# Stack transfers reordered and held, scores issued ahead in the third group, and a mask product over 128 rows in an eight-core transformer kernel

## The chip, the cores and the metric

The kernel runs on all 8 cores of one Trainium2 chip. Time is the device time of one execution in microseconds (us), that of the slowest core. Lower is better.

## What is computed

A decoder block (L0) is followed by a cross-attention layer (L1), both over the same 77-row context. Cut to what matters here:

```python
q, k, v = x @ q_w + q_b, x @ k_w + k_b, x @ v_w + v_b          # 16 heads of 32
x = layernorm(x + attention(q, k, v, mask_SxS) @ o_w + o_b)     # 2048 keys, masked
x = layernorm(x + attention(x @ cq_w + .., ctx @ ck_w + .., ctx @ cv_w + ..) @ co_w + co_b)
x = layernorm(x + relu(x @ lin1_w + lin1_b) @ lin2_w + lin2_b)  # 2048 hidden
s = einsum('bqhd,bkhd->bhqk', x @ Wq + bq, ctx @ Wk + bk) / 8   # L1: 16 heads of 64, 77 keys
s = where(mask_Bx77[:, None, None, :] == 0, -inf, s)
out = layernorm(softmax(s) @ (ctx @ Wv + bv) @ Wo + bo + x)
```

Everything is float32. x is 2 x 2048 x 512.

## The kernel before

Each core has 512 of the 4096 rows of x, as 4 tiles of 128. A float32 product is three fp32r products (`product`, lines 131 to 135): each operand is split into a high and a low half, and low x high, high x low and high x high are added in PSUM. Weights come in units of 1 MB (128 x 4 x 512) through a ring of two raw buffers (`Ring`), are rounded to the high half by ScalarE (line 203) or VectorE (line 201), and VectorE or GpSimd takes the rest (line 211).

**Self-attention.** The mask lets a query see only the last keys, so that the kernel works on a window of 384 keys. It first makes all queries and keys of the window. The heads are then regrouped by transfers from SBUF to SBUF into four "stacks" j = 0 to 3, each with four heads: on partitions 0 to 95 the high, high and low parts of the queries (`sync_q`, three DMAs of 256 KB) against the high, low and high parts of the keys (`sync_k`, three DMAs of 192 KB), on partition 96 a row of ones against the window's mask (`sync_bias`, 6 KB), and on partition 97 minus the row maxima of the scores against ones. All of these are issued by SyncE (SP), in the order written in the block at the end of the file.

TensorE works in the order of `attention_order()`, one list for all engines:
- value products, with the first pairs among them: a "near" pair (line 793) is two 128 x 384 score products of a stack, whose maxima VectorE takes (line 926). There are 32 pairs, 8 for each stack. Pairs 0 to 11 come ahead of the first score; the others go two for every three scores, so that pair 16, the first of stack 2, comes behind score 6 and pair 24, the first of stack 3, behind score 18.
- "rows" j (line 802) turns the maxima of stack j; ScalarE copies them and sends them by a DMA of 8 KB on its own queue to partition 97 (lines 882 and 890). Semaphore `rows_in[j]` counts its landing. Rows 0 come ahead of the first score, rows 1, 2 and 3 behind scores 7, 19 and 31.
- 48 scores (line 808), 12 for each stack; ScalarE takes the exponential of each (line 868). Scores 12, 24 and 36 wait for `rows_in` 1, 2 and 3. For scores 0 to 35 two PSUM banks are used in turn, so that a score waits for the exponential of the last but one; from score 36 (`AHEAD`) four more are made at once and six banks are used.
- weighing, sums of the weights, turning and spreading them (lines 819, 836, 844 and 850) for the group before.

In SP's order stack 2 follows stack 1 at once, stack 3 waits for `rows_in[0]`, and behind it come the units "o" and "cq" and, when all stacks have landed, the blocks of the large mask (1 MB each), which VectorE looks at to see whether the window is right.

**The rest.** The output product, three layer norms (each: VectorE lines 1171 to 1178, GpSimd's power on line 1190, VectorE line 1185, TensorE's turn on line 1198), the first cross-attention (no mask), the feed-forward part, and the second cross-attention. `Cross.tensor` makes 16 score groups (4 tiles x 4). In the second one a score group is masked by one product more, ahead of the others in the same bank (line 1391): a row of 128 ones against a row of 4 x 77 values that are 0 or a large negative number. The row is made by `vector_mask` (line 1355) from the context mask, and today VectorE does that ahead of the rests of the units lin1_2 to q1_0.

```python
pe.matmul(out[:, 0:4 * CTX], self.one_row[:, :],
          self.mask_row[:, :, :].rearrange("p h n -> p (h n)"), start=True, stop=False)
```

Of the kernel before, what the change touches and what calls it, by code (L numbers as in the profile page):

```python
# [70 lines left out]
VERDICT_BANK = 2  # L71
AHEAD, SCORE_BANKS = 36, (5, 4, 0, 1, 2, 3)

# [190 lines left out]


def attention_order():

# [17 lines left out]
    for s in range(SLOTS):  # L285
        if s < AHEAD:
            yield "score", s
        elif s == AHEAD:
            for first in range(s, s + 5):
                yield "score", first  # L290
        elif s + 4 < SLOTS:
            yield "score", s + 4
        j, r = divmod(s, WT * KC)
        pair = EARLY + s // 3 * 2 + s % 3
        if s % 3 < 2 and pair < PAIRS:
            yield "near", pair
        if r == 7 and j < JH - 1:
            yield "rows", j + 1
        if j > 0:
            if r == 3:  # L300
                yield "weigh", (j - 1, 2)
                yield "sum", (j - 1, 0)
                yield "sum", (j - 1, 1)
            if r == 7:
                yield "turn", j - 1
            if r == 10:
                yield "spread", j - 1
        if r == 11:
            yield "weigh", (j, 0)
            yield "weigh", (j, 1)  # L310
# [950 lines left out]
class Cross:  # L1261


    def __init__(self, k, setup, name, heads, hd, context, before, tail, q_units, o_units, q_kb, at, kd_kb, sc_kb,
# [21 lines left out]
        if self.masked:  # L1286
            self.one_row = k.at("one_row", mask_kb, [1, P], F32R)
            self.mask_i = k.at("context_mask", mask_kb + 0.5, [1, CTX], I32)
            self.mask_row = k.at("mask_row", mask_kb + 0.8125, [1, 4, CTX], F32R)
            self.mask_in, self.mask_made = k.sem("context_mask_in"), k.sem("mask_row_made")  # L1290
# [31 lines left out]
    def gpsimd_zero(self, pool):  # L1322
        for h in self.kd:
            pool.memset(h[:, :, :].bitcast(F32), 0.0).then_inc(self.zeroed, 1)
        if self.masked:
            pool.memset(self.one_row[:, :].bitcast(F32), 1.0).then_inc(self.zeroed, 1)

    def blocks(self, h):
# [23 lines left out]
    def vector_mask(self, dve):  # L1352
        dve.wait_ge(self.mask_in, 16)
        for h in range(4):
            dve.tensor_scalar(self.mask_row[:, h, :], self.mask_i[:, :], 0.0, -BIG, ALU.is_equal,
                              ALU.mult).then_inc(self.mask_made, 1)
# [23 lines left out]
    def tensor(self, pe):  # L1380
        k, banks, name = self.k, self.k.banks, self.name
        pe.wait_ge(self.kd_split, self.hg)
        if self.masked:
            pe.wait_ge(self.mask_made, 4)
            pe.wait_ge(self.zeroed, 3)
        for what, n in self.order():
# [258 lines left out]
def build(nc, a, out):  # L1645
    with ExitStack() as ctx:
# [99 lines left out]
        def vector_rest(dve):  # L1746
# [13 lines left out]
            c1.vector_v(dve)  # L1760
            second.vector_mask(dve)
            for name in ("lin1_2", "lin1_3", "lin2_0", "lin2_1", "lin2_2", "lin2_3", "q1_0"):
                ring.rest(dve, name)
            tail3.vector_all(dve)
            for o in range(second.ng):
# [8 lines left out]
        with nc.Block() as block:  # L1774

            @block.sync
            def _(sp):
# [11 lines left out]
                proj.evicted(sp, "q")  # L1789
                for j in range(2):  # L1790
                    proj.sync_q(sp, j)
                proj.evicted(sp, "k")
                proj.sync_k(sp, 0)
                proj.sync_bias(sp, 0)
                c0.sync(sp, "cv")
                sp.dma_start(c0.row[:, :], a["cv_b"].partition_broadcast(CTX)).then_inc(c0.row_in, 16)
# [3 lines left out]
                proj.sync_bias(sp, 2)  # L1800
                proj.sync_bias(sp, 3)
                for j in range(2, JH):
                    if j == JH - 1:

                        sp.wait_ge(att.rows_in[0], 16)
                    proj.sync_q(sp, j)
                    proj.sync_k(sp, j)
                ring.load(sp, "o")
                ring.load(sp, "cq")
                for j in range(JH):  # L1810
# [294 lines left out]
```

## Time and profile before

| | us |
|---|---|
| runs shown | 391.75, 393.09, 400.07; median 393.09 |
| the profiled execution | 391.76 |
| its span on the slowest core (6) | 390.0 |
| spans of the other cores | 379.6 to 389.2 |
| granted TensorE clock, mean by core | 0.959 to 0.974 |
| busy, core 6: TensorE, VectorE, ScalarE, GpSimd | 350.2, 222.9, 173.3, 168.5 |

The span runs from a core's first to its last instruction. The clock is given as a share of 2.4 GHz: 0.5 is 1.2 GHz. "PE" is TensorE's matmul, "PEld" its weight load, DVE is VectorE, ACT is ScalarE, POOL is GpSimd, SPq and ACTq are the instructions of SyncE and ScalarE that issue DMAs. A stretch in brackets is the idle time of the engine ahead of an instruction, with what ended it.

### The profile page before, as it was taken

How to read it: one execution, taken by the hardware profiler on the slowest of the kernel's cores; microseconds unless marked ns; L12 is line 12 of the kernel's file. 1: busy time of each engine (PE TensorE's matmuls, PEld its weight loads, DVE VectorE, ACT ScalarE, POOL GpSimd, SP SyncE). 2: the span in 40 equal slices, each digit the busy share in tenths (PEclk: the TensorE clock that was granted, in tenths of full speed). 3: DMA queues.
4: the chain of work that ended last, by engine and by line, in shares of the span. 5: the costliest groups of instructions: out<-in, count | busy, mean ns of one | idle time of the engine just before them, and what ended most of it. 6: DMA issues, size and time to landing. Idle time of an engine off the chain costs nothing.

```text
span 390.0 us, 5792 instructions; the slowest of 8 cores (379.6 to 390.0 us)
## 1 busy us (share of the span) xinstructions
PE 350.2 (90%) x2114; PEld 271.8 (70%) x2114; DVE 222.9 (57%) x393; ACT 173.3 (44%) x504; POOL 168.5 (43%) x154
## 2 busy tenths in 40 slices
PE   8998967888899499988899999899988899999993
PEld 7786744444337399966659888688867889877872
DVE  1574865264985873786765642611278534763465
ACT  3461015367563134977306767510223356665410
POOL 9400005056966553586136997500013914573112
PEclk9999989689899979999999999999999999999998
DMA  7998969942193004740032532333320300000001
GB/s 164 266 285 174 237 134 220 294 169 60 47 376 94 0 0 122 312 168 23 3 103 48 179 114 103 108 108 109 108 108 1 109 3 1 2 0 3 27 31 58
DMA packets 10262, 43.56 MB, mean 112 GB/s; under 512 B 1545, under 2 KB 1882, under 8 KB 6516
## 3 DMA queue, kind: packets, MB, share of 16 engines
q1 hardware_dynamic: 10100, 43.09, 36.7%
q8 instruction: 19, 0.31, 0.4%
q14 instruction: 15, 0.12, 0.1%
q10 hardware_dynamic: 128, 0.03, 0.0%
HBM read 36.51 MB, written 1.05 MB: 96 GB/s over the span
## 4 chain that ended last, share of the span: by engine, by line
PE 64%; DMA 10%; DVE 9%; ACT 5%; issue 5%; SPq 3%; POOL 2%; ACTq 0%; POOLq 0%; DVEq 0%
PE psum L133 15%; PE psum L135 14%; PE psum L134 14%; DMA weights_raw<-in_weights 5%; PE psum L819 3%; DMA q_stack<-most_row 3%; PE psum L1407 3%; PE psum L808 3%; PE psum L1426 3%; POOL rstd L1190 2%; PE psum L836 2%; DMA k_stack<-window_bias 2%; PE psum L701 2%; ACT weights L868 2%; PE psum L686 2%
## 5 line engine op out<-in xcount | busy, mean ns | idle before, releaser
L211 DVE TENSOR_TENSOR weights_lo<-weights_raw,weights_hi 128x512 fp32r<-128x512 f32 x40 | 36.2, 960 | 50.8 <-ACT weights_hi L203 50.8
L133 PE MATMUL psum<-x_t_hi,weights_lo 128*128 128x256 f32 (+1 forms) x176 | 57.6, 327 | 0.0
L135 PE MATMUL psum<-x_t_hi,weights_hi 128*128 128x256 f32 (+1 forms) x176 | 55.7, 317 | 0.0
L134 PE MATMUL psum<-x_t_lo,weights_hi 128*128 128x256 f32 (+1 forms) x176 | 55.6, 316 | 0.0
L1190 POOL TENSOR_TENSOR rstd<-var_eps,minus_half 128x1 f32<-128x1 f32 x16 | 15.7, 980 | 89.1 <-DVE var_eps L1177 85.8
L211 POOL TENSOR_TENSOR weights_lo<-weights_raw,weights_hi 128x512 fp32r<-128x512 f32 x32 | 42.4, 1338 | 19.7 <-DVE weights_hi L201 13.4
L203 ACT ACTIVATE weights_hi<-weights_raw 128x512 fp32r<-128x512 f32 x56 | 31.8, 625 | 35.8 <-PE psum L135 29.8
L926 DVE TENSOR_REDUCE minus_most<-psum 128x2 f32<-128x768 f32 x32 | 30.1, 955 | 24.9 <-PE psum L793 24.4
L972 POOL TENSOR_TENSOR weights_added<-weights,weights 128x512 f32<-128x512 f32 x12 | 15.3, 1306 | 59.4 <-ACT weights L868 59.4
L868 ACT ACTIVATE weights<-psum 128x512 f32<-128x512 f32 x48 | 27.0, 605 | 26.9 <-PE psum L808 26.8
L134 PEld LDWEIGHTS psum<-x_t_lo,weights_hi 128*128 128x128 f32 x176 | 34.3, 195 | 2.1
L133 PEld LDWEIGHTS psum<-x_t_hi,weights_lo 128*128 128x128 f32 x176 | 34.1, 194 | 2.2
L135 PEld LDWEIGHTS psum<-x_t_hi,weights_hi 128*128 128x128 f32 x176 | 33.9, 193 | 2.4
L808 PE MATMUL psum<-q_stack,k_stack 98*128 98x512 f32 x48 | 21.3, 486 | 10.2 <-DMA q_stack<-most_row 6.3
L1477 ACT ACTIVATE second_weights<-psum,second_neg_max 128x77 f32<-128x77 f32 x64 | 19.9, 324 | 17.4 <-DVE second_neg_max L1513 17.4
L133 PE MATMUL psum<-weights_hi,hidden_lo 128*128 128x512 f32 x64 | 25.6, 401 | 1.4 <-ACT hidden_raw L1632 1.4
L1204 ACT ACTIVATE x_t_hi<-psum 128x512 fp32r<-128x512 f32 x12 | 7.2, 596 | 42.0 <-PE psum L1198 42.0
L135 PE MATMUL psum<-weights_hi,hidden_hi 128*128 128x512 f32 x64 | 25.4, 397 | 0.0
L134 PE MATMUL psum<-weights_lo,hidden_hi 128*128 128x512 f32 x64 | 25.3, 396 | 0.0
L808 PEld LDWEIGHTS psum<-q_stack,k_stack 98*128 98x128 f32 x48 | 9.8, 208 | 21.6 <-ACT weights L868 8.3
L1641 POOL TENSOR_TENSOR hidden_lo<-hidden_raw,hidden_hi 128x512 fp32r<-128x512 f32 x16 | 22.8, 1438 | 4.7 <-ACT hidden_raw L1632 4.7
L1477 ACT ACTIVATE cross_weights<-psum,cross_neg_max 128x77 f32<-128x77 f32 x64 | 19.9, 332 | 9.4 <-DVE cross_neg_max L1513 9.3
(169 smaller groups left out, 845.3 us busy)
## 6 DMA issues: line engine op xcount, KB each, us to landing
weights_raw<-in_weights SPq DMA_DIRECT2D x18, 1024.0 KB, 5.2
mask<-in_mask_blocks SPq DMA_DIRECT2D x4, 1024.0 KB, 13.7
q_stack<-query_chunks_hi SPq DMA_DIRECT2D x8, 256.0 KB
v_raw<-in_weights SPq DMA_DIRECT2D x2, 1024.0 KB, 9.7
k_stack<-key_chunks_hi SPq DMA_DIRECT2D x8, 192.0 KB
own_x_t<-in_x_t SPq DMA_DIRECT2D x4, 256.0 KB, 7.1
weights_raw<-in_weights SPq DMA_DIRECT2D x4, 256.0 KB, 7.6
weights_raw<-in_weights SPq DMA_DIRECT2D x2, 512.0 KB, 11.7
```

The source lines that it names most:

```text
L133: pe.matmul(out, w[1], x[0], start=first, stop=False)
L134: pe.matmul(out, w[0], x[1], start=False, stop=False)
L135: return pe.matmul(out, w[0], x[0], start=False, stop=last)
L203: eng.activation(hi, src, ACT.Copy).then_inc(self.hi_done[s % 2], 1)
L211: eng.tensor_tensor(self.halves[s % 2][1][:, c, :], self.raw[u % 2][:, c, :], self.halves[s % 2][0][:, c, :].bitcast(F32), ALU.subtract).t ...
L808: pe.matmul(out, proj.keys[0:ROWS, j, o, kt * P:(kt + 1) * P], proj.q[0:ROWS, j, o, :], start=True, stop=True).then_inc(banks.ready, 1)
L868: act.activation(self.weights[kt][:, o, :], banks.bank(f"s{n}"), ACT.Exp, scale=self.SCALE).then_inc(banks.read_of(f"s{n}"), 1)
L926: dve.tensor_reduce(self.most[j][:, 2 * r:2 * r + 2], banks.pair(f"n{n}")[:, :, 0:WIN], AX.X, ALU.max, negate=True).then_inc(banks.read_of ...
L972: pool.tensor_tensor(self.both[:, o, :], self.weights[0][:, o, :], self.weights[1][:, o, :], ALU.add).then_inc(self.added, 1)
L1190: pool.tensor_tensor(self.rstd[t][:, :], self.var_eps[t][:, :], self.setup.half[:, :], ALU.pow).then_inc(self.rstd_done, 1)
L1477: last = act.activation(self.sc[t % 2][:, g * 4 + h, :], banks.bank(f"{name}_s{n}")[:, h * CTX:(h + 1) * CTX], ACT.Exp, bias=self.neg[:, c ...
L1641: pool.tensor_tensor(self.h[1][:, o, :], self.raw[:, o % self.RING, :], self.h[0][:, o, :].bitcast(F32), ALU.subtract).then_inc(self.split, 1)
```

## The change

Four things are changed.

1. Scores: `AHEAD` is 31 instead of 36 and the banks' order is another. At score 31 four scores (31 to 34) are made at once, at score 32 the 35th, and none of the next group ahead of step 36; there five are made at once, as before.
2. Transfers: the query part of stack 1 goes behind the key part and mask row of stack 0. Stack 2 now waits for `rows_in[0]` too; "o" goes between stacks 2 and 3, "cq" behind stack 3.
3. The mask product has 128 rows: ones everywhere in the one operand, and in the other the mask in row 0 and zeros in rows 1 to 127, which GpSimd writes.
4. `vector_mask` goes behind the rests of seven weight units, directly ahead of the third layer norm.

```diff
-AHEAD, SCORE_BANKS = 36, (5, 4, 0, 1, 2, 3)
+AHEAD, SCORE_BANKS = 31, (4, 0, 1, 2, 3, 5)
+def scores_at(s):
+
+    last = JH * WT * KC
+    group = last - WT * KC
+    if s < AHEAD:
+        made = s, s + 1
+    elif s < group:
+        made = (s, s + 4) if s == AHEAD else (s + 3, s + 4)
+        made = min(made[0], group), min(made[1], group)
+    else:
+        made = (s, s + 5) if s == group else (s + 4, s + 5)
+        made = min(made[0], last), min(made[1], last)
+    for n in range(*made):
+        yield "score", n
...
-            self.one_row = k.at("one_row", mask_kb, [1, P], F32R)
+            self.one_row = k.at("one_row", mask_kb, [P, P], F32R)
...
-            self.mask_row = k.at("mask_row", mask_kb + 0.8125, [1, 4, CTX], F32R)
+            self.mask_row = k.at("mask_row", mask_kb + 0.8125, [P, 4, CTX], F32R)
...
+            pool.memset(self.mask_row[:, :, :].bitcast(F32), 0.0).then_inc(self.zeroed, 1)
...
         dve.wait_ge(self.mask_in, 16)
+        dve.wait_ge(self.zeroed, 4)
         for h in range(4):
-            dve.tensor_scalar(self.mask_row[:, h, :], self.mask_i[:, :], 0.0, -BIG, ALU.is_equal,
+            dve.tensor_scalar(self.mask_row[0:1, h, :], self.mask_i[:, :], 0.0, -BIG, ALU.is_equal,
...
-            second.vector_mask(dve)
             for name in ("lin1_2", "lin1_3", "lin2_0", "lin2_1", "lin2_2", "lin2_3", "q1_0"):
                 ring.rest(dve, name)
+            second.vector_mask(dve)
             tail3.vector_all(dve)
...
                 proj.evicted(sp, "q")
-                for j in range(2):
-                    proj.sync_q(sp, j)
+                proj.sync_q(sp, 0)
                 proj.evicted(sp, "k")
                 proj.sync_k(sp, 0)
                 proj.sync_bias(sp, 0)
+                proj.sync_q(sp, 1)
                 c0.sync(sp, "cv")
...
+                sp.wait_ge(att.rows_in[0], 16)
                 for j in range(2, JH):
-                    if j == JH - 1:
-
-                        sp.wait_ge(att.rows_in[0], 16)
                     proj.sync_q(sp, j)
                     proj.sync_k(sp, j)
-                ring.load(sp, "o")
-                ring.load(sp, "cq")
+                    ring.load(sp, ("o", "cq")[j - 2])
```

## Rows read from the trace of the kernel before

**Rows 1.** Spans and mean granted clock of two of the cores.

```profile
core 2: 389.1 us, clock 0.962
core 6: 390.0 us, clock 0.966
```

**Rows 2.** TensorE's waits, 38 to 125 us: total, times, longest.

```profile
PE psum L808 <- DMA q_stack<-most_row: 6.3, 2, 3.6
...
PE psum L793 <- DMA k_stack<-window_bias: 0.9, 2, 0.6
```

**Rows 3.** TensorE's longest wait, 312 to 380 us, in the second cross-attention.

```profile
PE psum L1426 <- DVE second_att_lo L1534: 0.4, 1, 0.4
```

**Rows 4.** Windows: length, then busy PE, PEld, DVE, ACT, POOL; clock, DMA share, GB/s.

```profile
69.00:77.00 8.00, 7.74 (x34) 3.60 (x34) 2.87 (x3) 3.21 (x6) 0.00 (x0) 0.57 1.02 290
...
305.00:380.00 75.00, 74.43 (x553) 62.45 (x552) 37.91 (x99) 38.80 (x165) 30.67 (x33) 1.00 0.06 23
```

**Rows 5.** Timeline of TensorE around one mask product: start, us, instruction.

```profile
326.68 0.28 PE L135 MATMUL psum<-x_t_hi,weights_hi 128*128 128x256 f32 x1
326.88 0.40 PE L1391 MATMUL psum<-mask_row,one_row 1*128 1x308 f32 x1
327.21 0.34 PE L133 MATMUL psum<-second_kd_hi,second_q_lo 128*128 128x154 f32 x1
327.39 0.27 PE L134 MATMUL psum<-second_kd_lo,second_q_hi 128*128 128x154 f32 x1
```

**Rows 6.** The same where the first cross-attention's scores, without a mask, begin.

```profile
145.23 0.28 PE L135 MATMUL psum<-x_t_hi,weights_hi 128*128 128x256 f32 x1
145.34 0.31 PE L133 MATMUL psum<-cross_kd_hi,cross_q_lo 128*128 128x308 f32 x1
145.49 0.30 PE L134 MATMUL psum<-cross_kd_lo,cross_q_hi 128*128 128x308 f32 x1
```

**Rows 7.** Timeline of SP's DMA issues, core 6.

```profile
27.66 2.57 SPq L518 DMA_DIRECT2D q_stack<-query_chunks_hi  x2
...
32.25 0.87 SPq L518 DMA_DIRECT2D k_stack<-key_chunks_hi  x1
...
55.64 1.14 SPq L518 DMA_DIRECT2D q_stack<-query_chunks_hi  x2
...
61.05 1.94 SPq L187 DMA_DIRECT2D weights_raw<-in_weights  x2
64.09 0.33 SPq L408 DMA_DIRECT2D mask<-in_mask_blocks  x1
```

**Rows 8.** First scores of groups 0, 1 and 2 on TensorE, core 6.

```profile
55.66 0.50 PE L808 MATMUL psum<-q_stack,k_stack 98*128 98x512 f32 x1 [3.55 <-DMA q_stack<-most_row]
...
69.26 0.50 PE L808 MATMUL psum<-q_stack,k_stack 98*128 98x512 f32 x1 [2.77 <-DMA q_stack<-most_row]
...
87.94 0.50 PE L808 MATMUL psum<-q_stack,k_stack 98*128 98x512 f32 x1
```

**Rows 9.** First score of group 0 on core 2.

```profile
53.95 0.50 PE L808 MATMUL psum<-q_stack,k_stack 98*128 98x512 f32 x1 [0.77 <-DMA q_stack<-most_row]
```

**Rows 10.** Core 6, q_stack: landing times of the four maxima rows.

```profile
DMA to landing us min/median/max: 1.8/3.2/6.9
```

**Rows 11.** Timeline of ScalarE, core 6: the second and third maxima rows are sent.

```profile
62.34 0.51 ACTq L890 DMA_DIRECT2D q_stack<-most_row  x1
...
81.76 0.53 ACTq L890 DMA_DIRECT2D q_stack<-most_row  x1
```

**Rows 12.** Group 2, core 6: TensorE ahead of score 34.

```profile
99.28 0.50 PE L808 MATMUL psum<-q_stack,k_stack 98*128 98x512 f32 x1 [0.90 <-ACT weights L868]
```

**Rows 13.** VectorE, core 6: the spread of group 1, and the third layer norm's first step.

```profile
97.45 0.97 DVE L935 COPY inverse_spread<-inverse_sums 128x512 f32<-128x512 f32 x1
...
287.15 0.69 DVE L1171 TENSOR_TENSOR stream<-psum,stream 128x512 f32<-128x512 f32 x1
```

**Rows 14.** Tile mask_row, core 6: durations in ns, min/median/max, first and last start.

```profile
L1355 DVE TENSOR_SCALAR mask_row<-context_mask x4: 180/1297/1321, 208.9 to 211.5; 1x77 fp32r<-1x77 int32 x4
```

More of the change, by code:

```diff
@@ L285, in attention_order @@
     for s in range(SLOTS):
[L286 to L292, printed above, removed]
+        yield from scores_at(s)
         j, r = divmod(s, WT * KC)
@@ L1384, in tensor @@
             pe.wait_ge(self.mask_made, 4)
-            pe.wait_ge(self.zeroed, 3)
+            pe.wait_ge(self.zeroed, 4)
         for what, n in self.order():
```

## The prediction

> **What bounds the kernel now.** First the cores side by side: cores 2 and 6 end within 1 us of each other [rows 1], so a gain counts only if the slowest cores all have it. Then TensorE by stages. The reader is to see two different kernels. From 305 us on TensorE is busy 74.43 of 75.00 us with its clock at the upper level [rows 4], and its longest wait is 0.4 us [rows 3]: a piece of matmul time that goes there is the kernel's time. In self-attention it waits for transfers: 6.3 us in two waits for a maxima row, 0.9 us for the last piece of a stack [rows 2]. There the other engines, the transfers and the order of the list decide. All sums below are made against the profiled execution, 391.76 us with a span of 390.0; the median of the runs shown is 393.09, 1.3 above it.
>
> **The mask product over 128 rows.** Today's product has one row on each side. In the timeline the matmul ahead of it starts at 326.68, the mask's at 326.88, the next at 327.21 and the one behind at 327.39 [rows 5]: 0.71 us from first to last. Its weight load is not slipped under the product before, nor the next load under it. Where scores begin without a mask, all operands have 128 rows: 0.11 us from the last query product (145.23) to the first score product (145.34), and 0.15 for that one of 308 columns (to 145.49) [rows 6]. A 128-row mask product has 308 columns too, and the 154-column one behind it takes the usual 0.11. So 0.11 + 0.15 + 0.11 = 0.37, and 0.34 us go. 16 such products: 5.4 us. Bounds: 0 (the time hangs on something else than the rows) to 5.4. TensorE has no waits there to swallow it, but a round of VectorE, ScalarE and GpSimd must now fit into a shorter step, and the waits that I see (0.4) would grow where four groups follow each other fast; I take 4.9.
>
> That a weight load costs the same at one row as at 128 is also what the Trainium skill says ("TensorE: Matmul & The Clock Gate", section LDWEIGHTS: the columns count, not the contraction rows), and the loads' own durations agree. By that rule alone the edit brings nothing and the sum would be 4.9 us higher; it is a rival below. Against it stands the gap on both sides of the load [rows 5].
>
> **What the mask costs elsewhere.** GpSimd writes 128 x 308 zeros and a 128-column instead of one-row strip of ones, between two hidden_lo operations whose readers come 20 us later: nothing on the path; without that cover it would be under 1 us. `vector_mask` moves ahead of the third layer norm. There VectorE's first step (287.15) follows the last rest with no idle time [rows 13], so four more operations in front push the whole chain. They last 180 to 1321 ns each [rows 14]; the long ones ran while GpSimd was working. At 287 GpSimd waits for VectorE, so I take the short one, 4 x 0.18 less some overlap, +0.6 us. Bounds 0 (the layer norm's input is late anyway) and 4 x 1.32 = 5.3. Taking them away from 208.9 brings nothing: VectorE waits there for ScalarE.
>
> **Stack order and the hold.** (a) The three query transfers of stack 1 (two take 2.57 us to issue [rows 7]) leave the time in which SP waits for the keys at 32.25, so the transfer engines are idle there and do the work later. Stack 0 lands up to 1.6 us earlier (my estimate: what is moved off from ahead of it), which is worth at most the wait of 0.9 - 0.6 = 0.3 us on core 6 [rows 2] and nothing on a core without it. Stack 1 and the context's weights behind it land later: bounds 0 and +2.6, taken +0.6, on top of a wait of 0.6.
>
> (b) With stack 2 held back, the first maxima row travels alone. Landing takes 1.8 us at best and 6.9 at worst [rows 10]. Core 6 waits 3.55 us ahead of score 0, of which 2.4 should go; core 2 waits only 0.77 [rows 8, 9], it has its row in time already. Gain: 0 to 2.4, over the slowest cores 0.5.
>
> (c) Stack 2 now starts when row 0 lands. Today stack 3 does that: issue from 55.64, the next thing behind its landing at 64.09 [rows 7], that is 8.4 us from row to stack. Pair 16 stands behind score 6, some 5.5 to 6 us behind score 0 (score 0 at 55.66, row 1 sent behind score 7 at 62.34 [rows 8, 11]). TensorE is in order, so it stands still 2.4 to 3 us at pair 16, and behind it score 7 and row 1 wait. Row 1 is sent some 10 us behind row 0's landing instead of 6.7. In return, "o" has nearly landed by then. Today row 1 takes 6.9 us to land since "o" and "cq", issued at 61.05, are ahead [rows 7, 10, 11]; now it has the rest of "o" in front, some 3.3 us. 10 + 3.3 = 13.3 against today's 69.26 - 55.66 = 13.6 [rows 8]: a draw, at clocks as today.
>
> The Trainium skill has it that a transfer engine takes turns between queue rows packet by packet ("DMA: Bandwidth & Descriptors", Queues, rings and completion order). By that a row on ScalarE's own queue would never wait for a whole 1 MB load. The 6.9 against 1.8 us [rows 10] speak against it.
>
> (d) Everything on SP's queue behind stack 2 comes one stack later: stack 3, "cq" and the mask blocks by 6 to 8 us. Stack 3 is needed at score 18, late enough. But the mask blocks now run when row 2 is sent at 81.76. Score 24 starts at 87.94 without a wait [rows 8, 11], so there are 6.2 us; a landing of 6.9 costs 0.7, one of 1.8 nothing. Taken over cores with less room, +0.9.
>
> Sum of (a) to (d): +0.3 - 0.5 - 0.3 + 0.9 = +0.4. Ends: -2.5 and, with the clock, +6 (rival 1).
>
> **Scores ahead in group 2.** Today score 34 waits 0.90 us for an exponential [rows 12], and scores 33 to 35 and the spread are strung along ScalarE. With scores 31 to 35 made at once, TensorE waits for one thing instead: the spread, which needs VectorE's copy, done at 97.45 + 0.97 = 98.42 [rows 13]. Today's score 34 is at 99.28, and it, the spread and score 35 take some 1.1 us (an estimate: two scores of 0.4 and four short turns), so that the weighing starts at 100.4. Now the spread is at 98.5 and the weighing 0.4 behind it, 1.5 us earlier. ScalarE gets score 36 earlier by the same, VectorE's looks at the mask move up with the divide. -1.5; bounds 0 and -2.3 (the whole stretch back to score 33's wait).
>
> **Sum.** -4.9 + 0.6 + 0.4 - 1.5 = -5.4: 391.76 - 5.4 = 386.4 us.
>
> **Rivals.**
> 1. *The hold costs more than the rest brings* (the slower side). Place: pair 16 and score 24. TensorE stands still for 2.4 us, and row 2 lands 0.7 us late. Idle time ahead of score 12 (2.77 us [rows 8]) is followed by a stretch at 0.57 of the clock, 1.2 GHz for most of it, with 7.74 us of matmul in 8 [rows 4]; one more such stretch costs (1 - 0.57) x 7.74 = 3.3 us. With core 2's zero gain at row 0: 2.4 + 0.7 + 3.3 = 6.4 instead of 0.4, so 392.4. It decides from 5.8 us on. For it: three slow cores run at the lower level already. Against: row 1 has less in front than today. Chance 0.12.
> 2. *The change does nothing where it should do most*: the mask product costs what it did. 386.4 + 4.9 = 391.3. For it: the equal load durations. Against: the gaps in rows 5. Chance 0.05.
> 3. *The mask's four operations run at 1.3 us each.* 386.4 + 5.3 - 0.6 = 391.1. Against: GpSimd has nothing to do there. Chance 0.05.
> 4. *The hold pays.* The slow cores keep 2.4 us at row 0 and one cold stretch of some 1.5 to 3.3 us goes, since the idle time ahead of score 0 shrinks from 3.55 to about 1 us. 386.4 - 2.4 + 0.5 - 1.6 = 382.9. For it: only the self-attention makes the cores differ. Against: the new stand at pair 16. Chance 0.20.
>
> **How the numbers follow.** Forecast 0.58, rivals 0.12, 0.05, 0.05 and 0.20. The forecast's own range is 384 to 389. The range over the cases, 382.0 to 391.0, holds rival 4 and touches rivals 2 and 3; it leaves out rival 1. A change of 2% of 393.09 is 7.9 us, about what a measurement of this kernel tells from none. Faster than 385.2 are most of rival 4 and a small part of the forecast: 0.25. Slower than 401 needs rival 1 twice over: 0.03. The rest, 0.72, is within 2%.
>
> **What would show it.** Mask products: 0.37 us from the matmul before to the second behind, 16 times; if it is still 0.71, rival 2. VectorE: four operations of 0.1 to 0.2 us at 287 and the first layer norm step right behind. Row 0 landing in about 1.9 us on every core. Pair 16 starting 8 to 8.5 us behind score 0, with TensorE idle 2 to 3 us before it; if it doesn't wait, (c) is wrong. Row 2 landing later than 1.8 us. The weighing of group 2 some 1 to 1.5 us closer behind row 3's sending. Wrong altogether if time moves in the feed-forward part, which nothing here touches.

## The result: 2.2% slower, and the profile after

The changed kernel took 400.94 us (median of four, 400.5 to 401.4), beside 395.18 for the kernel before on the same chip: a ratio of 1.0217 with a 95% interval of 1.0181 to 1.0253. The forecast was 386.4 with a range to 391.0, so it missed on the wrong side, and beyond rival 1 as well. The profiled execution took 400.5 us:

```profile
core: us from the first to the last instruction, mean granted TensorE clock
core 0: 397.8 us, clock 0.944
core 1: 392.2 us, clock 0.953
core 2: 386.4 us, clock 0.972
...
core 5: 398.6 us, clock 0.945
```

The next table is made of start times in the timelines (mean of eight cores unless cores are named): pair 0 to pair 8, the sending of a maxima row (its ACTq instruction) to the score that waits for it, and so on. The "join" is the first matmul of the output product, behind the self-attention. It tells at once where to look.

| us | pair 0 to 8 | row 0 sent to score 0 | to row 1 sent | to score 12 | to row 2 sent | to score 24 | row 3 sent to score 36 | to score 47 | to the join |
|---|---|---|---|---|---|---|---|---|---|
| before | 9.5 | 3.1 | 6.9 | 6.2 | 12.0 | 5.0 | 6.4 | 5.7 | 8.3 |
| after | 13.3 | 1.9 | 11.3 | 7.8 | 11.4 | 5.4 | 9.2 | 7.1 | 8.3 |
| after, cores 1, 2, 7 | 13.7 | 1.9 | 11.3 | 7.6 | 11.9 | 5.5 | 3.0 | 9.4 | 8.3 |
| after, cores 3, 5, 6 | 13.3 | 2.0 | 11.4 | 8.2 | 11.2 | 4.8 | 13.7 | 5.8 | 8.3 |

Two losses stand ahead of score 12. One behind row 3 hits only some cores (0 and 4 too, with 11.8 and 11.6). Behind the join the one change of more than 0.5 us is in the second cross-attention, from the first mask product to the last: 43.8 before, 39.6 after (39.4 on core 5). TensorE's waits on core 5, 38 to 125 us, answer to [rows 2]:

```profile
PE psum L860 <- DVE inverse_spread L945: 10.6, 2, 9.7
PE psum L818 <- DMA q_stack<-most_row: 5.3, 2, 4.5
PE psum L803 <- DMA k_stack<-key_chunks_hi: 3.4, 1, 3.4
PE psum L711 <- DMA cv_raw<-in_weights: 3.0, 1, 3.0
```

In [rows 2] there was a wait for a row and a small one for a stack. Here all four name something that the change moved. In TensorE's timeline (line numbers are 10 higher than before in this part) they are:

```profile
47.61 1.96 PE L711 MATMUL psum<-cv_raw,context_t 128*77 128x512 f32 x2 [2.97 <-DMA cv_raw<-in_weights]
...
55.36 0.50 PE L818 MATMUL psum<-q_stack,k_stack 98*128 98x512 f32 x1 [0.73 <-DMA q_stack<-most_row]
...
64.05 1.01 PE L803 MATMUL psum<-k_stack,q_stack 97*128 97x384 f32 x2 [3.45 <-DMA k_stack<-key_chunks_hi]
...
75.40 0.80 PE L818 MATMUL psum<-q_stack,k_stack 98*128 98x512 f32 x1 [4.53 <-DMA q_stack<-most_row]
```

Pair 16 is at 64.05, 8.7 us behind score 0. Score 12 is at 75.40. Why row 1, sent at 66.73, lands so late is read in what SP and ScalarE issue:

```profile
55.33 1.27 SPq L528 DMA_DIRECT2D q_stack<-query_chunks_hi  x2
...
60.95 0.93 SPq L187 DMA_DIRECT2D weights_raw<-in_weights  x1
61.92 1.59 SPq L528 DMA_DIRECT2D q_stack<-query_chunks_hi  x2
...
66.19 1.91 SPq L528 DMA_DIRECT2D k_stack<-key_chunks_hi  x1
```

```profile
66.73 0.51 ACTq L900 DMA_DIRECT2D q_stack<-most_row  x1
```

Stack 2 goes from 55.33, "o" at 60.95, and then nothing stops SP from issuing all of stack 3, 61.92 to 68.10. When the row is sent, "o" and nearly the whole of stack 3 are ahead of it.

The third loss is on VectorE and GpSimd, core 5:

```profile
101.52 9.53 DVE L945 COPY inverse_spread<-inverse_sums 128x512 f32<-128x512 f32 x1
110.98 0.67 DVE L430 TENSOR_REDUCE least_mask<-mask 128x1 f32<-128x512 int32 x1
```

```profile
96.00 5.00 POOL L211 TENSOR_TENSOR weights_lo<-weights_raw,weights_hi 128x512 fp32r<-128x512 f32 x4
100.96 4.93 POOL L982 TENSOR_TENSOR weights_added<-weights,weights 128x512 f32<-128x512 f32 x4
105.85 4.92 POOL L211 TENSOR_TENSOR weights_lo<-weights_raw,weights_hi 128x512 fp32r<-128x512 f32 x4
```

The copy of [rows 13] lasts 9.53 us instead of 0.97, and it ends at 111.05, 0.28 us behind the end of GpSimd's row of operations (110.77). Its own time is shorter than either: in the kernel before, the copy of group 2, which meets no operation of GpSimd, is

```profile
110.69 0.43 DVE L935 COPY inverse_spread<-inverse_sums 128x512 f32<-128x512 f32 x1
```

and the 24 copies there that meet one (three on each core) end some 0.28 us behind it. So the 0.97 of [rows 13] holds a wait for one operation of GpSimd, and the 9.53 one for eight. On core 1 the copy of group 1 lasts 0.99, and GpSimd's four sums take 6.68 us instead of 4.93; I read that as giving way to the copy and to the comparison behind it, whose times they overlap:

```profile
101.67 0.99 DVE L945 COPY inverse_spread<-inverse_sums 128x512 f32<-128x512 f32 x1
...
104.24 2.43 DVE L441 TENSOR_TENSOR mask_differs<-mask,first_row 128x1536 f32<-128x1536 int32 x1
```

```profile
101.11 6.68 POOL L982 TENSOR_TENSOR weights_added<-weights,weights 128x512 f32<-128x512 f32 x4
```

```profile
107.91 1.09 ACT L878 ACTIVATE weights<-psum 128x512 f32<-128x512 f32 x2 [2.47 <-POOL weights_added L982]
```

So a core that isn't shut out wins 3.4 us ahead of score 36 and loses 3.8 up to score 47: exponential 36 waits for those late sums. In TensorE's records of 102 to 111 us core 5 does nothing, and it goes on at the lower level:

```profile
102.00:111.00 9.00, 0.00 (x0) 0.00 (x0) 9.00 (x2) 2.58 (x6) 8.77 (x8) 0.68 0.00 1
111.00:116.00 5.00, 4.80 (x21) 1.61 (x22) 4.75 (x6) 0.00 (x0) 0.00 (x0) 0.54 0.00 0
```

The mask product, last, against [rows 5] and [rows 14], in TensorE's and in VectorE's timeline:

```profile
328.98 0.28 PE L135 MATMUL psum<-x_t_hi,weights_hi 128*128 128x256 f32 x1
329.10 0.30 PE L1403 MATMUL psum<-mask_row,one_row 128*128 128x308 f32 x1
329.24 0.23 PE L133 MATMUL psum<-second_kd_hi,second_q_lo 128*128 128x154 f32 x1
329.31 0.28 PE L134 MATMUL psum<-second_kd_lo,second_q_hi 128*128 128x154 f32 x1
```

```profile
300.36 0.51 DVE L1367 TENSOR_SCALAR mask_row<-context_mask 1x77 fp32r<-1x77 int32 x4
300.80 0.67 DVE L1181 TENSOR_TENSOR stream<-psum,stream 128x512 f32<-128x512 f32 x1
```

0.33 us from the matmul ahead to the second behind, where it was 0.71 (the median of the 16 on every core, before and after); four mask operations in 0.51 us. The way from the first to the last mask product shrinks by less than 16 times 0.38 us, since TensorE now waits there for VectorE where it waited 0.2 us before, core 5:

```profile
PE psum L1419 <- DVE second_weights_t L1536: 1.2, 2, 0.8
```

Beside ratios the experiments are compared by a **mean span**: that of all cores in a kernel's timed executions, less that of the kernel before on the same chip, plus or minus two standard errors. In some executions, of every kernel, some cores had a granted clock of 0.914 or less; the mean span leaves out the cores under 0.93, since without that the last eight kernels can't be compared.

### The profile page after: what moved, and what is told of

Its sections match the earlier page's. It is cut to its first block, busy times and chain, and to the rows that moved or that the text cites. A ratio compares the mean times of both kernels' runs of the same rounds, so it can differ in the third digit from the quotient of the medians.

```text
span 398.6 us, 5794 instructions; the slowest of 8 cores (386.4 to 398.6 us)
## 1 busy us (share of the span) xinstructions
PE 346.2 (87%) x2114; PEld 273.8 (69%) x2114; DVE 226.9 (57%) x393; ACT 173.5 (44%) x504; POOL 166.9 (42%) x155
## 4 chain that ended last, share of the span: by engine, by line
PE 62%; DVE 13%; DMA 11%; issue 5%; SPq 3%; ACT 3%; POOL 2%; POOLq 0%; ACTq 0%; DVEq 0%
PE psum L133 14%; PE psum L135 13%; PE psum L134 13%; PE psum L829 3%; DMA cv_raw<-in_weights 3%; PE psum L711 3%; DMA q_stack<-most_row 3%; PE psum L1419 3%; DMA own_x_t<-in_x_t 3%; PE psum L1438 3%; DVE inverse_spread L945 3%; POOL rstd L1200 2%; PE psum L818 2%; DMA weights_raw<-in_weights 2%; SPq L528 2%
## 5 line engine op out<-in xcount | busy, mean ns | idle before, releaser
L211 DVE TENSOR_TENSOR weights_lo<-weights_raw,weights_hi 128x512 fp32r<-128x512 f32 x40 | 35.0, 931 | 56.2 <-ACT weights_hi L203 56.2
L211 POOL TENSOR_TENSOR weights_lo<-weights_raw,weights_hi 128x512 fp32r<-128x512 f32 x32 | 40.8, 1291 | 17.9 <-DVE weights_hi L201 11.6
L818 PE MATMUL psum<-q_stack,k_stack 98*128 98x512 f32 x48 | 20.4, 488 | 7.1 <-DMA q_stack<-most_row 5.3
L803 PE MATMUL psum<-k_stack,q_stack 97*128 97x384 f32 x64 | 21.5, 426 | 3.8 <-DMA k_stack<-key_chunks_hi 3.4
## 6 DMA issues: line engine op xcount, KB each, us to landing
v_raw<-in_weights SPq DMA_DIRECT2D x2, 1024.0 KB, 11.3
weights_raw<-in_weights SPq DMA_DIRECT2D x2, 512.0 KB, 11.9
```

The costliest lines, as they stand in the source:

```text
L211: eng.tensor_tensor(self.halves[s % 2][1][:, c, :], self.raw[u % 2][:, c, :], self.halves[s % 2][0][:, c, :].bitcast(F32), ALU.subtract).t ...
L803: last = pe.matmul(out[:, i, 0:WIN], proj.q[0:BIASED_ROWS, j, o, qt * P:(qt + 1) * P], proj.keys[0:BIASED_ROWS, j, o, :], start=True, stop ...
L818: pe.matmul(out, proj.keys[0:ROWS, j, o, kt * P:(kt + 1) * P], proj.q[0:ROWS, j, o, :], start=True, stop=True).then_inc(banks.ready, 1)
```

## The experiments

Each starts from the kernel before unless it says otherwise.

| kernel | ratio | mean span, us |
|---|---|---|
| 1 mask product alone | 0.9844 [0.9785, 0.9903] | -4.4 ± 1.9 |
| 2 stack order alone | none | +2.0 ± 1.6 |
| 3 hold alone | 1.0100 [1.0016, 1.0185] | +4.7 ± 1.7 |
| 4 scores ahead alone | 1.0149 [1.0092, 1.0205] | +2.3 ± 2.7 |
| 5 as 4, GpSimd stops once | none | +1.1 ± 1.7 |
| 6 as 4, reciprocal from PSUM | 1.0310 [1.0205, 1.0415] | +10.5 ± 1.4 |
| 7 changed kernel without scores ahead | 1.0077 [1.0031, 1.0123] | +4.6 ± 0.9 |
| 8 as 3, "o" behind stack 3 | 1.0096 [1.0054, 1.0137] | +3.8 ± 1.0 |
| 9 mask product, scores ahead, two repairs | none | -3.5 ± 3.2 |
| 10 changed kernel, two repairs | none | +5.2 ± 2.7 |
| 11 as 8, stack 3 held too | none | +13.2 ± 2.3 |
| 12 as 9, "o" and "cq" behind row 1 | none | -3.6 ± 2.5 |
| 13 mask product, "o" and "cq" behind row 1 | none | -4.7 ± 2.0 |
| 14 as 9, a look first | none | -7.1 ± 2.4 |
| 15 as 14, "o" and "cq" behind row 1 | none | -7.6 ± 2.0 |
| 16 as 8, rounding moved | 1.0216 [1.0051, 1.0381] | +2.9 ± 2.0 |

**The four parts, one at a time.** Kernels 1 to 4 carry the hunks of the diff unchanged: 1 has parts 3 and 4, 2 only `sync_q(sp, 1)` behind the mask row of stack 0, 3 only the hold with "o" and "cq" between and behind, 4 only part 1.

> The kernel before with the mask product over 128 rows and the mask made ahead of the third layer norm, nothing else. Theory: these parts brought in the changed kernel what was forecast, since its stretch from the first to the last mask product fell from 43.8 to 39.4 us. Then -4.5 to -5 us on every core, and the four mask operations cost 0.3 to 0.6. Rival (row count is free, the gain there came from elsewhere): 0.

> The kernel before with the query part of stack 1 behind the key part of stack 0, nothing else. Theory: stack 1 and the context weights land 3 to 5 us later, since the transfer engines stand idle ahead of them and the row of 77 x 2 KB is slow, so that the stretch from the first pair to pair 8 grows from 9.2 to 13 us and the kernel by 2 to 4 us. Rival: the delay in the changed kernel comes from elsewhere, then 0 to -1 us.

> The kernel before with stack 2 held for the first maxima row, and the unit o between stacks 2 and 3, nothing else. Theory: the first row lands in 1.9 us on all cores (-1 to -2), pair 16 waits 3 to 4 us, and the second row lies behind o and all of stack 3 (landing 8 to 9 us instead of 5 to 7), so the stretch from score 0 to score 12 grows from 13 to 19 us: +4 us in all. If the 8 to 9.5 us for which VectorE's copy of the spread stands still in five cores of the changed kernel hang on the hold (later weights for GpSimd), they show here too and it is +10; if they hang on the scores ahead, not.

> The kernel before with the scores ahead in the third group and the banks' new order, nothing else. Theory A (the scores ahead bring the copy and GpSimd's run of operations into step): in some cores the copy of the spread lasts 8 to 9.5 us instead of 1.0, the stretch from score 24 to 47 takes 29 us instead of 22, and the kernel is 4 to 8 us slower. Theory B (the stand still has to do with the hold, or comes by chance to the kernel before as well): the copy lasts 1.0 us and the kernel is within 1 us of before, as the gain of 1.5 us is taken back by GpSimd's adds.

Kernel 1 came nearly as forecast: first to last mask product 39.4 us on six cores and 40.9 on two, instead of 43.8. In kernel 2 pair 0 to 8 grew from 9.5 to 14.0 (13.3 in the changed kernel). The mechanism of step (a) shows in the transfers of 28 to 36 us, core 1, here in the kernel before (last two columns: DMA share, GB/s),

```profile
28.00:36.00 8.00, 7.71 (x36) 6.39 (x35) 4.76 (x9) 2.88 (x6) 0.00 (x0) 1.00 0.99 200
```

and in kernel 2:

```profile
28.00:36.00 8.00, 8.00 (x42) 7.20 (x41) 5.61 (x10) 4.37 (x8) 0.00 (x0) 1.00 0.71 152
```

Those 8 us bring 48 GB/s less, 0.4 MB, and the context's value weights behind stack 1 come late (TensorE waits 2.2 us for them there, 3.7 on core 5). Of the 4.6 us more than half is hidden: pair 0 comes 1.2 us earlier behind the last of the key products of 384 columns, and the way from score 0 to score 12 is 1.6 shorter. Kernel 3 has the stand at pair 16 (3.5 us on core 5), row 1 sent 11.3 behind score 0 and score 12 another 7.9 later. Its copies last 1.0 us in all cores: the hold doesn't shut out VectorE. Kernel 4 does, in cores 1, 2 and 6. Core 1:

```profile
97.76 9.53 DVE L945 COPY inverse_spread<-inverse_sums 128x512 f32<-128x512 f32 x1
```

From row 3's sending to score 47 these three take 19.0 us, the other five 11.7, the kernel before 12.0: the mean is 2.4 more, as its mean span says, and the slowest core sets the ratio.

**What shuts the copy out, and what all four are without it.**

Kernel 5 puts two lines ahead of GpSimd's sums, kernel 6 replaces reciprocal and copy:

```diff
+                        if j == 2 and o == 1:
+                            pool.wait_ge(att.repeated, 2)
                         att.gpsimd_add(pool, j, o)
...
-        dve.reciprocal(self.one[:, :, :], banks.bank(f"t{j}").rearrange("p (t o r) -> p t o r", o=KC, r=HD0)[
-            :, :, :, 0]).then_inc(banks.read_of(f"t{j}"), 1)
-        dve.wait_ge(banks.read_of(f"t{j}"), banks.drained(f"t{j}"))
-        dve.tensor_copy(self.spread[:, :].rearrange("p (t o r) -> p t o r", o=KC, r=HD0),
-                        self.one[:, :, :].unsqueeze(3).to_broadcast([P, T, KC, HD0])).then_inc(self.repeated, 1)
+        dve.reciprocal(self.spread[:, :], banks.bank(f"t{j}")).then_inc(banks.read_of(f"t{j}"), 1)
```

> Scores ahead in group 2, and GpSimd's second sum of group 2 held until VectorE's copy of the inverse sums is done, so that GpSimd stops once while the copy waits. Theory A (the copy is shut out for as long as GpSimd's operations follow each other without a gap): the copy lasts at most 1.3 us in all 8 cores, no core takes more than 4 us from row 3's sending to score 36, where three of eight took 13.1 to 13.7 with the scores ahead alone. In all cores score 36 to score 47 stays at 7.8 to 9.5 us (exponentials behind GpSimd's late sums). Time within 1 us of the kernel before. Rival B (the 9.5 us have another cause, such as the bank order or what VectorE waits for): some cores still show a copy of 8 to 9.5 us and the time stays 5 us over the kernel before.

> Scores ahead in group 2, and in all groups one reciprocal of 512 columns from PSUM into the spread instead of a reciprocal of 16 and a copy from SBUF to SBUF. Theory A: an operation of VectorE that reads only PSUM isn't shut out by GpSimd: no operation of 8 to 9.5 us in any core, row 3's sending to score 36 in 2.5 to 3.5 us everywhere; the time within 1.5 us of the kernel before or a little under. Rival B: any write of VectorE to SBUF beside GpSimd's run is shut out (some cores keep 8 to 9.5 us in the reciprocal, +5 us). Rival C: a wide reciprocal costs over 2 us each, and the time is 1 to 2 us over the kernel before without any shut-out.

> The changed kernel without the scores ahead: the 128-row mask product, query stack 1 behind key stack 0, and the hold. Theory A: the copy lasts 1.0 us in all cores, score 36 to 47 takes 5.6 to 5.8, row 0's sending to score 0 1.9, score 0 to row 1's sending 11.3, row 1's sending to score 12 some 8 us; mask product -4.1, hold +4 to +5, order 0 to +2 against the kernel before: 392 to 396 where it has 393.1. Rival B (the cold and late start of the first groups itself makes the later stall): a copy of 8 us or more in some core, and 399 or more.

Kernel 5: copies of 0.98 to 1.02 us in all eight cores, 3.0 us from row 3's sending to score 36 everywhere. GpSimd stands for 0.36 us (core 5):

```profile
88.67 1.28 POOL L982 TENSOR_TENSOR weights_added<-weights,weights 128x512 f32<-128x512 f32 x1
90.31 5.26 POOL L982 TENSOR_TENSOR weights_added<-weights,weights 128x512 f32<-128x512 f32 x3 [0.36 <-DVE inverse_spread L945]
```

Theory A holds: one gap in GpSimd's row is enough. The time is that of the kernel before within its error, as row 3's sending to the join is 3.0 + 9.2 + 8.3 = 20.5 us, before 6.4 + 5.7 + 8.3 = 20.4. Kernel 6 went by rival C in kind; its price of 1 to 2 us was far too low. On core 6:

```profile
97.07 3.36 DVE L942 RECIPROCAL inverse_spread<-psum 128x512 f32<-128x512 f32 x1 [1.67 <-PE psum L854]
...
101.94 6.40 DVE L441 TENSOR_TENSOR mask_differs<-mask,first_row 128x1536 f32<-128x1536 int32 x1
```

The wide reciprocal is never held off, but takes 3.36 us, so that the join comes 16.4 us behind score 47 instead of 8.3; and now the comparison with two operands in SBUF is held off (6.40 where it was 2.76, and 6.0 to 7.3 on all cores). TensorE waits 6.9 us there for the second wide reciprocal, which VectorE begins only behind this comparison and the looks at the mask. Kernel 7 showed copies of 1.0 to 1.3 and 1.0077: hold, order and mask product together are +4.6, and what is left of the changed kernel's 1.0217 falls to the scores ahead.

The Trainium skill has a rule for this ("SBUF — State Buffer", section SBUF: two separate sides): a VectorE operation that needs a second port, such as one with two SBUF inputs or a copy in a two-port mode, and any GpSimd operation share a pair of ports as an exclusive lock, taken for a whole instruction by whichever starts first. Which mode this copy is in no row shows. The traces agree in kind: the copy and the comparison with two SBUF inputs were held off, and the reciprocal from PSUM never was. By the rule as it is worded the copy would wait out one operation of GpSimd, and the copies of 0.97 to 1.02 us do just that. The shut-out copies go beyond it: they were kept out for up to eight operations of 1.3 us.

**What the hold costs.**

Kernels 8 and 16 move the wait for `rows_in[0]` ahead of the loop over stacks 2 and 3 and leave "o" and "cq" behind it. Kernel 11 has the first edit below, kernels 12, 13, 15 and 16 the second:

```diff
                 for j in range(2, JH):
-                    if j == JH - 1:
-
-                        sp.wait_ge(att.rows_in[0], 16)
+                    sp.wait_ge(att.rows_in[j - 2], 16)
...
-                    if j == 1 and r % 3 == 0:
-                        ring.round(act, "o", (r // 3,))
+                    if j == 1 and r >= 8:
+                        ring.round(act, "o", (r - 8,))
```

> The hold alone, with the output weights and the context's query weights both behind stack 3 instead of the first of them between stacks 2 and 3. TensorE's stand at pair 16 (3.4 to 4 us) comes from stack 2's start at row 0's landing and stays; row 1 is sent 11.3 us behind score 0. Theory A: row 1 waits for everything that SP issued ahead of it, so without the output weights in front it lands some 2.5 to 3 us earlier (5 to 5.5 us from sending to score 12 instead of 7.9), and the time is 1.5 to 3 us under the hold alone (1.010 times the kernel before), so 1.002 to 1.006. Rival B: stack 3 alone is what it waits for: 7.9 stays and so does 1.010.

> The hold doubled: stack 2 waits for row 0's landing and stack 3 for row 1's, output and context query weights behind stack 3. Theory A: every stack takes some 8 us from its release to the pair that reads it, every row that has nothing ahead of it lands in 1.9 us: row 1's sending to score 12 falls from 6.2 to 1.9 to 2.2, and score 12 to row 2's sending grows from 12.0 to 15 to 16.5 by a second stand, at pair 24. Together -0.5 to -1 us against the same kernel without the second hold (1.0096): 1.004 to 1.010. Rival B: the stand doesn't come back since the stack has time until score 18: score 12 to row 2's sending stays at 12 and the ratio falls to 1.000 or under.

> The hold alone with the output and context query weights behind stack 3, and ScalarE's rounding of the output weights moved from scores 12, 15, 18, 21 to 20 to 23. Theory A: in the same kernel without the move ScalarE stood still for the output weights (2.3 us) with the exponentials of the scores behind it; without that score 12 to row 2's sending is 9 to 11 us instead of 12.0 and the stand at pair 16 (3.4 to 4 us) is all that is left of the hold's price, against 1.2 us from row 0 travelling alone: 1.002 to 1.006 of the kernel before. Rival B: the lower clock behind the stand is what costs, score 12 to row 2's sending stays near 12, and 1.008 or more.

In kernel 8 row 1's sending to score 12 fell from 7.9 to 6.2 us, with 0.7 of waiting for the row on cores 1 and 5 instead of 2.4 to 2.6. TensorE's waits on core 1, 50 to 100 us, in kernel 3 and then in kernel 8:

```profile
PE psum L808 <- DMA q_stack<-most_row: 2.6, 1, 2.6
```

```profile
PE psum L808 <- DMA q_stack<-most_row: 0.7, 1, 0.7
```

The rest is work behind the stand (granted clock 0.62 from 64 to 70 us on that core). So "o" was most of what the row waited for. The ratio stayed, 1.0096, but by these intervals it can't tell 1.7 us, which are 0.4%. I had overlooked ScalarE, which rounds "o" between exponentials and now stood for it. ScalarE's waits on core 1, 50 to 100 us, in kernel 8:

```profile
ACT weights_hi L203 <- DMA weights_raw<-in_weights: 2.3, 1, 2.3
```

and in kernel 11, where "o" is later still:

```profile
ACT weights_hi L203 <- DMA weights_raw<-in_weights: 6.2, 1, 6.2
```

Score 12 to row 2's sending is 19.5 us there; the stand at pair 24 that I expected isn't in the waits, so kernel 11 says nothing on the price of a second hold, and both of its theories fell. It does show that row 1's sending to score 12 stays at 6.3 us with nothing ahead of the row. Kernel 16 takes ScalarE's wait away: score 12 to row 2's sending 9.4. Its +2.9 in the mean span doesn't tell it from kernel 8's +3.8, and its ratio's interval, 1.005 to 1.038, settles nothing. I take what is left to be the stand (3.6 to 4.2 us on cores 0, 1 and 5) and the slow stretch behind it, less 1.2 from row 0.

**Can the scores ahead pay?** Kernels 9, 10, 12, 14 and 15 have two repairs, kernel 5's stop and

```diff
+                        dve.wait_ge(att.added, 3 * KC)
                         choice.vector_window(dve)
...
+                pool.wait_ge(choice.seen, choice.COMPARED)
                 ring.rest(pool, "cq")
```

Kernels 14 and 15 also put VectorE's first look at a block of the mask ahead of that wait. Kernels 12, 13 and 15 hold "o" and "cq" until `rows_in[1]`.

> The kernel before with the 128-row mask product, the scores ahead, GpSimd stopped once for VectorE's copy, and VectorE's comparison of the mask's last columns held until GpSimd's sums of group 2 are done (GpSimd's split of the context's query weights waits for that comparison in turn). Theory A: the comparison of 2 to 2.9 us was what made GpSimd's last sum late for exponential 36, so score 36 to 47 falls from 7.8 to 9.7 us to 5.7 to 6.7, while row 3's sending to score 36 stays at 3.0; with the mask product's -4 to -6 that makes 0.972 to 0.980 of the kernel before (382 to 385.5 where it has 393.1). Rival B: scores ahead brings nothing whatever is mended, since ScalarE's chain of exponentials sets the end of the group: score 36 to 47 stays at 8 or more and the ratio is that of the mask product alone, 0.984.

> The changed kernel itself with the same two repairs (GpSimd stopped once for the copy, the comparison held until the sums are done). Theory A: what the scores ahead cost there is the shut-out copy (6.5 us on the slowest core) and nothing else: all cores 3.0 us from row 3's sending to score 36 and 5.7 to 6.7 to score 47, and 0.995 to 1.003 of the kernel before, where the changed kernel has 1.022 and the one without scores ahead 1.008. Rival B: the shut-out copy moves to another place (VectorE's comparison lasts 5 us or more beside GpSimd's split): 1.008 or more.

> As the first of these (no hold of stack 2, stack order as before), and the output and context query weights held until row 1 has landed, with ScalarE's rounding of the output weights moved from scores 12, 15, 18, 21 to 20 to 23. Theory A: row 1 waited for the weights that SP had issued ahead of it; now only stack 3's rest is in front: from row 1's sending to score 12 2 to 4 us where the mask product alone has 4.0 to 8.3 (mean 5.3), and nothing else waits for the weights: 2 us under the first of these, 0.967 to 0.976. Rival B: the held transfers collide with row 2 and the mask blocks (row 2's sending to score 24 grows from 4.8 to 7) and the gain is given back: not under 0.976.

> The kernel before with two edits: the 128-row mask product, and the output and context query weights held until row 1 has landed, with ScalarE's rounding of the output weights moved to scores 20 to 23. Score 12 to row 2's sending 9.1 to 10.1 us where the kernel before has 10.1 to 13.2 (mean 12.0), row 1's sending to score 12 4 to 6; row 2 lands later (score 24 comes 6 us behind its sending instead of 5). Theory A: 1.5 to 2.5 us under the mask product alone (0.984), so 0.977 to 0.981. Rival B: row 2's wait gives it all back: 0.983 or more.

> The mask product, the scores ahead and GpSimd stopped once for the copy, as in the kernel without hold before, but VectorE's first look at a mask block is put ahead of the held comparison, into its 2.2 us of waiting, instead of behind it. Theory A: what the held comparison gave back was the inverse of group 2, started late behind the looks (2.7 us of TensorE's waiting for the spread, against 0.9). Now the looks end before that inverse is due: row 3's sending to score 36 3.0, score 36 to 47 6.5 to 6.7, score 47 to the join 8.3 to 9.0 instead of 11.7; against the mask product alone -2 to -3.5 us: 0.975 to 0.980. Rival B: the exponentials and the sums behind them give it back in another place (score 47 to the join 10.5 or more), and the ratio is that of the mask product alone, 0.983 or more.

> Both of these together: mask product, scores ahead with the two repairs and the look first, output and context query weights behind row 1. Theory A: the parts add, 0.969 to 0.976 of the kernel before. Rival B: one of them eats the other, 0.978 or more.

On cores 4 to 7, those with a clock over 0.93, kernel 9 needs 3.0 + 6.5 + 11.7 = 21.2 us from row 3 to the join. Exponential 36 is in time, and what was won is lost behind VectorE's looks. In its timelines of VectorE and of TensorE, core 4:

```profile
98.77 4.47 DVE L430 TENSOR_REDUCE least_mask<-mask 128x1 f32<-128x2048 int32 x2
103.16 0.25 DVE L942 RECIPROCAL inverse_sums<-psum 128x16 f32<-128x16 f32 x1
```

```profile
104.01 1.09 PE L860 MATMUL psum<-ident,inverse_spread 128*128 128x128 f32 x4 [2.71 <-DVE inverse_spread L945]
```

Kernel 14, core 3, has the look first and the reciprocal waits for TensorE again:

```profile
90.30 2.27 DVE L430 TENSOR_REDUCE least_mask<-mask 128x1 f32<-128x2048 int32 x1
92.62 1.76 DVE L441 TENSOR_TENSOR mask_differs<-mask,first_row 128x1536 f32<-128x1536 int32 x1
...
98.66 0.26 DVE L942 RECIPROCAL inverse_sums<-psum 128x16 f32<-128x16 f32 x1 [0.30 <-PE psum L854]
```

That is 3.0 + 6.5 + 8.7 = 18.2, 2.2 under before, on the four cores with a clock over 0.93. The mean span is -7.1 ± 2.4 where the mask product alone has -4.4 ± 1.9: the right way and the right size, but with both errors, 3.1, the difference of 2.7 could be none. So the trace shows a gain of the scores ahead once VectorE's list is in order, and the executions don't yet prove it. Kernel 10 shows no shut-out copy, but I expected 0.995 to 1.003 and its +5.2 is that of kernel 7 (+4.6): with two repairs only, the part is at nothing and the hold remains. Freeing row 1 is rival B's case. Against kernel 1, kernel 13 has 3.9 us less from score 12 to row 2's sending and 1.2 less ahead of it; 2.2 more for row 2's landing and 1.8 more from score 24 to row 3 take most of it back, and the mean spans don't tell kernel 13 from 1, 12 from 9, or 15 from 14. How much of the 3.9 is the moved rounding by itself wasn't tried. Kernel 12's row 1 needed 4.6 us to score 12 and not the 2 to 4 of its theory A. Kernels 14 and 15 are the shortest of the study: 377.9 and 377.5 of mean span beside 385.0. The shortest execution of 15 took 382.53; there is no interval for the ratio of either.

## Why the prediction was wrong, by its own steps

**Mask product (-4.9): right.** Measured -4.2 from the first product to the last, 0.33 instead of the forecast 0.37 us at the one shown, and -4.4 ± 1.9 for the part. The waits that were to take back 0.5 took back more. Rival 2 is out: the load of a 128-row operand takes 0.19 us and that of one row 0.18, as the Trainium skill has it ("TensorE: Matmul & The Clock Gate", section LDWEIGHTS), but the time lay around the load. `vector_mask` (+0.6): +0.3 in the way from the first product that reads `hidden_lo` to the first mask product (63.3 to 63.6), four operations of 0.18; rival 3 is out.

**(a) Stack order: the mechanism right, the size wrong.** The idle transfer engines are there. Pair 0 came 1.0 earlier behind the last of the key products of 384 columns (0.3 forecast), and the way from it to pair 8 was 3.8 longer; "taken +0.6", with an upper bound of +2.6, priced what stands behind the moved transfers too low. Alone it cost +2.0 ± 1.6.

**(b) Row 0 alone (-0.5): right in kind,** 1.9 us on every core, a gain of 1.2.

**(c) "A draw" at row 1: the failed step.** The stand at pair 16 came where it was put, 8.7 us behind score 0, at 3.4 to 4.2 us instead of 2.4 to 3. But the row was sent 11.3 us behind score 0 (10 forecast) and needed 7.8 to score 12 (3.3 forecast), so 19.1 instead of 13.3. The term of -0.3 was +6.0 in the mean of the cores (13.1 before). The sentence "now it has the rest of 'o' in front" left out stack 3, which the same hunk lets SP issue at once behind "o". I had counted what the hold delays and not what it no longer delays. With "o" out of the way (kernel 8) score 12 came 1.7 us sooner behind the sending, so transfers on SP's queue do delay the row on ScalarE's. Not all of the 7.8 is landing, though: with nothing ahead of the row (kernel 11) 6.3 stay, which "3.3 us" for the rest of "o" left out.

**(d) Row 2 behind the masks (+0.9):** +0.4.

**Scores ahead (-1.5): wrong in sign.** The spread came earlier, as worked out, by more than forecast. Two things weren't in the sum: the sums of GpSimd that exponential 36 waits for, which take the gain back in a good core, and the shut-out copy, which costs 5 to 7 us net in the others. [Rows 13] show the copy at 0.97, at a time when GpSimd was working; I took its duration as a constant, and more than half of it was a wait. That no rival was about VectorE beside GpSimd is the gap in the list.

**The sum.** Rival 1 had the place (pair 16) and one cold stretch, at 392.4. In the two profiled executions the way from pair 0 to the join grew from 75.6 to 88.8 us in the mean of the cores: 3.8 up to pair 8, 6.0 from score 0 to score 12 and 4.3 behind row 3's sending, less 1.2 at row 0. Hold and order with the mask product are +4.6 (kernel 7); alone the three give 2.3 with an error of 3, so the mean spans leave open whether they make each other worse. The traces point that way: kernel 2 hides 1.6 us of the late transfers between score 0 and score 12 (13.1 to 11.5), but under the hold this way is 19.3 in kernel 3 and 19.4 in kernel 7, with nothing hidden. That is one execution of each. With the scores ahead the mean span is 394.5 (on another chip than kernel 7's 389.9), and the slowest core of the profile is one of the shut-out ones.

## What to carry to other kernels

When a wait on an issuing queue is moved, write down everything that the queue issues between the new release and the next small transfer that matters: all of it is in front. When an engine's operation is pulled forward, look at what the engine that can hold it off does at the new time, and at the next consumers of the others: a gain has to be followed to the join. On eight cores a part that costs nothing in five cores and 7 us in three can cost nearly all of the 7 (5.9 by kernel 4's ratio).

## What the runs showed of the hardware

A copy of 128 x 512 from SBUF to SBUF on VectorE takes 0.43 us by itself. Where it meets a GpSimd operation it ends 0.28 us behind that one's end, which makes 0.97 to 1.02 of it in most copies of group 1. It can last 7.9 to 9.5 us when GpSimd's operations follow each other without a gap: in 8 of 16 cores of the two traces with scores ahead unrepaired, in 1 of 72 of the nine traces without them (8.64 us, kernel 11), and in none of the six with GpSimd's stop (48 cores). What decides it in one core and not in another isn't settled: in kernel 4 GpSimd's first sum began 0.57 us ahead of the copy in cores that were shut out and in cores that weren't. A reciprocal of 128 x 512 from PSUM takes 3.36 us, of 128 x 16 0.26.
